# A fused two-layer graph network: the start of its first adjacency pass, the share of row reads, and the work between the passes

## The diff under test

Before the pass: x is loaded in five parts, and three adj tiles are requested behind the first two (four panels of 512 rows). DVE makes the statistics of these four panels, normalises two of them, and the pass begins; ACT normalises the others. The statistics of the other twelve panels are made on DVE between the first units, and their n0 on ACT. In the first pass one pair of two, not one of three, reads its transposed tile as "r" (60 such tiles, not 40). Between the passes the edge term is no longer added by DVE: `e_sum` is put in the last column of `g0` and the edge weights in the last row of `w_self`, so that the matmul with `w_self` adds it. The second normalisation goes to ACT. The maxima of the logits are taken in four quarters between the `n1L` of the panels. In all three normalisations of the whole x the 64 `bn_aggr` become eight operations on all blocks (`moments`).

```diff
+def moments(nc, ch, stats, mean, v, t):
+    ch.sync()
+    ch.mark(nc.vector.tensor_tensor(t, stats[:, :, 1], stats[:, :, 4], ALU.subtract))
+    ch.mark(nc.vector.tensor_tensor(v, stats[:, :, 2], stats[:, :, 5], ALU.add))
+    ch.mark(nc.vector.tensor_tensor(mean, stats[:, :, 1], stats[:, :, 4], ALU.add))
+    ch.sync()
+    ch.mark(nc.vector.tensor_tensor(t, t, t, ALU.mult))
+    ch.mark(nc.vector.tensor_scalar(v, v, 1.0 / P, EPS, ALU.mult, ALU.add))
+    ch.mark(nc.vector.tensor_scalar(mean, mean, 0.5, None, ALU.mult))
+    ch.sync()
+    ch.mark(nc.vector.scalar_tensor_tensor(out=v, in0=t, scalar=0.25, in1=v, op0=ALU.mult, op1=ALU.add))
...
+        X_PARTS = [(0, 2), (2, 4), (4, 8), (8, 12), (12, 16)]
+        EARLY = 4
+        EARLY_DVE = 2
...
+        def n0_scalar(act, p):
+            act.wait_ge(stats_ready, 1 if p < EARLY else 2)
+            for b in range(p * BPP, (p + 1) * BPP):
+                ins = nc.scalar.activation(g0[:, b, 0:P - 1], accT[:, b * P:(b + 1) * P - 1], ACT.Identity,
                                            bias=shift0[:, b:b + 1], scale=rstd[:, b:b + 1])
+            ins.then_inc(n0_ready_act, 1)
...
+        def stats_vector(v, ch, k):
+            v.wait_ge(x_in[k], 16)
+            for b in range(X_PARTS[k][0] * BPP, X_PARTS[k][1] * BPP):
+                ch.mark(nc.vector.bn_stats(stats[:, b, :], accT[:, b * P:(b + 1) * P]))
+
+        def rstd_vector(v, ch, first, end):
+            some = slice(first * BPP, end * BPP)
+            moments(nc, ch, stats[:, some, :], mv[:, some, 0], vpe[:, some], tmp[:, some])
+            rsqrt_steps(nc, ch, vpe[:, some], rstd[:, some], tmp[:, some])
...
-            if not u.diag and pairs % 3 == 1:
+            if not u.diag and pairs % 2 == 1:
                 u.tile_r = len(tiles)
                 tiles.append((u, "r"))
...
             def _(sp):
-                setup_sync(sp)
+                load_x(sp, 0)
+                load_x(sp, 1)
                 for t, (u, side) in enumerate(tiles):
+                    if 3 <= t < 6:
+                        load_x(sp, t - 1)
...
+                setup_loads(act)
+                split(units[0])
+                act.wait_ge(consts_done, CONSTS)
                 weights(0)
+                for p in range(EARLY_DVE, EARLY):
+                    n0_scalar(act, p)
+                split(units[1])
                 for u in units[2:]:
                     split(u)
+                    if 5 <= u.n < 5 + PANELS - EARLY:
+                        n0_scalar(act, u.n - 5 + EARLY)
...
                     if u.n + 1 < len(units):
                         split(units[u.n + 1])
+                    if u.n < 3:
+                        stats_vector(v, ch, u.n + 2)
+                    if u.n == 3:
+                        rstd_vector(v, ch, EARLY, PANELS)
+                    if u.n == 22:
+                        small_vector(v, ch)
...
-                for p in range(PANELS):
-                    act.wait_ge(n1_turned, p + 1)
-                    nc.scalar.activation(n1H[:, p * W:(p + 1) * W], bank[2 + p % 4][:], ACT.Copy).then_inc(n1H_done, 1)
+                act.wait_ge(shift1_ready, 1)
+                for p in range(PANELS + 1):
...
+                        for b in range(BPP):
+                            blk = p * BPP + b
+                            ins = nc.scalar.activation(nb[:, p % 4, b * P:(b + 1) * P], xn[:, blk, :], ACT.Identity,
+                                                       bias=shift1[:, blk:blk + 1], scale=rstd[:, blk:blk + 1])
...
-                ch.mark(nc.vector.tensor_tensor(e_sum[:], e_sum[:], e_cols[:], ALU.add))
+                nc.vector.tensor_tensor(g0[:, :, P - 1:P], e_sum[:].unsqueeze(2), e_cols[:].unsqueeze(2), ALU.add
+                                        ).then_inc(e_placed, 1)
...
-                        for b in range(q * BPP, (q + 1) * BPP):
-                            ch.mark(nc.vector.scalar_tensor_tensor(out=xn[:, b, :], in0=w_edge[:],
-                                                                   scalar=e_sum[:, b:b + 1], in1=xn[:, b, :],
-                                                                   op0=ALU.mult, op1=ALU.add))
...
-                for b in range(BLOCKS):
-                    ch.mark(nc.vector.bn_aggr(mv[:, b, :], stats2[:, b, :]))
+                moments(nc, ch, stats2, mv[:, :, 0], vpe[:], tmp[:])
...
+                for q in range(PANELS):
+                    v.wait_ge(n1H_done, q + 1)
+                    nc.vector.tensor_tensor(n1L[:, q * W:(q + 1) * W], bank[2 + q % 4][:],
+                                            n1H[:, q * W:(q + 1) * W].bitcast(F32), ALU.subtract).then_inc(n1L_done, 1)
+                    if q % 4 == 1 and q > 4:
+                        maxima(q // 4 - 1)
+                maxima(3)
...
             def _(pe):
+                pe.wait_ge(e_placed, 1)
+                pe.wait_ge(w_edge_in, 16)
...
-                for b in range(BLOCKS):
-                    ch.mark(nc.vector.bn_aggr(mv[:, b, :], stats3[:, b, :]))
+                moments(nc, ch, stats3, mv[:, :, 0], vpe[:], tmp[:])
```

More of the change, by code:

```diff
@@ L155, in program @@
         w_last = sbu("w_last", [P, P])
-        w_edge = sbu("w_edge", [P, P])
         bias0 = sbu("bias0", [P, P])
@@ L178, in program @@
             accT = sb("accT", [P, N])
[L179 to L182, removed]
             iwH = sb("iwH", [P, 2, 2, W], F32R)
@@ L188, in program @@
             w_last_self = sb("w_last_self", [P, P])
+            shift0 = sb("shift0", [P, BLOCKS])
+            stats = stats3
         with ExitStack() as st:
@@ L207, in program @@
                 cwT = sbv("cwT", [P, W])
+                shift1 = sbv("shift1", [P, BLOCKS])
                 sums_by_block = sbv("sums_by_block", [BLOCKS, P])
@@ L264, in program @@
         experts_in = sem("experts_in")
-        x_in = [sem(f"x_in{c}") for c in range(4)]
+        x_in = [sem(f"x_in{c}") for c in range(5)]
         ident_zero = sem("ident_zero")
@@ L276, in program, with load_x, setup_loads @@
         weights_done = sem("weights_done")
[L277 to L294, removed]
+        w_self_rest = sem("w_self_rest")
+        w_edge_in = sem("w_edge_in")
+        e_placed = sem("e_placed")
+        X_PARTS = [(0, 2), (2, 4), (4, 8), (8, 12), (12, 16)]
+        EARLY = 4
+        EARLY_DVE = 2
+        def load_x(sp, k):
+            first, end = X_PARTS[k]
+            sp.dma_start(accT[:, first * W:end * W].rearrange("p (b d) -> p b d", d=P),
+                         x[first * W:end * W, :].rearrange("(b p) d -> p b d", p=P)).then_inc(x_in[k], 16)
+        loads = [(w_self, w_gnn0[0:P, :]), (w_last_self, w_gnn0[P - 1, :].partition_broadcast(P)), (w_nbr, w_gnn0[P:2 * P, :]),
+                 (w_last, w_gnn0[2 * P - 1, :].partition_broadcast(P)),
+                 (bias0, bias_gnn0.partition_broadcast(P)), (bias1, bias_gnn1.partition_broadcast(P)),
+                 (w_l1, w_gnn1), (router, router_t), (gate, gate_w),
+                 (gate_row, gate_b.partition_broadcast(P)), (gate_row2, gate_bias.partition_broadcast(P)),
+                 (b1s0, b1_0), (b2s0, b2_0), (b1s1, b1_1), (b2s1, b2_1)]
+        def setup_loads(act):
             for dst, src in loads:
@@ L299, in setup_scalar, with n0_landed, small_scalar @@
                               ).then_inc(experts_in, 16)
[L300 to L303, removed]
+        def n0_scalar(act, p):
+            act.wait_ge(stats_ready, 1 if p < EARLY else 2)
+            for b in range(p * BPP, (p + 1) * BPP):
+                ins = nc.scalar.activation(g0[:, b, 0:P - 1], accT[:, b * P:(b + 1) * P - 1], ACT.Identity,
                                            bias=shift0[:, b:b + 1], scale=rstd[:, b:b + 1])
-                if b % BPP == BPP - 1:
-                    ins.then_inc(n0_ready_act, 1)
+            ins.then_inc(n0_ready_act, 1)
+        def n0_landed(eng, p):
+            if p < EARLY_DVE:
+                eng.wait_ge(n0_ready, p + 1)
+            else:
+                eng.wait_ge(n0_ready_act, p - EARLY_DVE + 1)
+        def small_scalar(act):
             act.wait_ge(small_in, 16 * len(loads))
@@ L309, in setup_scalar @@
             nc.scalar.activation(gateHL[:, 0:E], gate[:], ACT.Copy).then_inc(smallH_done, 1)
+        CONSTS = 7
         def setup_gpsimd(pool):
@@ L319, in setup_gpsimd @@
             nc.gpsimd.memset(scrap_p[:], 0.0).then_inc(consts_done, 1)
+            nc.gpsimd.memset(g0[:, :, P - 1:P], 1.0).then_inc(consts_done, 1)
             nc.gpsimd.memset(e_rows[:], 0.0).then_inc(consts_done, 1)
             nc.gpsimd.memset(e_cols[:], 0.0).then_inc(consts_done, 1)
-        def setup_vector(v):
-            ch = Chain(v, dve)
+        def stats_vector(v, ch, k):
+            v.wait_ge(x_in[k], 16)
+            for b in range(X_PARTS[k][0] * BPP, X_PARTS[k][1] * BPP):
+                ch.mark(nc.vector.bn_stats(stats[:, b, :], accT[:, b * P:(b + 1) * P]))
@@ new lines, in rstd_vector @@
+        def rstd_vector(v, ch, first, end):
```

(124 more changed lines are left out.)

## The computation

```python
x = x + gnn0(layernorm(x), adj)    # (n, adj @ n, einsum('ij,ji->i', adj, adj)) @ weight + bias
x = x + moe0(layernorm(x))         # 8 experts, softmax router, top 2, gelu
x = x + gnn1(layernorm(x), adj)    # d * (adj + I) * d @ (n @ weight) + bias, d = rsqrt(row sums)
x = x + moe1(layernorm(x))         # 8 experts, top 2, relu
def layernorm(x): return (x - mean(x)) / sqrt(var(x) + 1e-5)    # over the 128 features
```

## Where the time went without the edit

| what | us or share |
|---|---|
| median of 3 runs | 2630.0 (2628.25 to 2635.35) |
| the profiled execution, time / span | 2632.9 / 2631.1 |
| PE / DVE / ACT / POOL busy | 93% / 90% / 51% / 34% |
| mean granted TensorE clock (share of full) | 0.968 |
| DMA, mean over the span | 256 GB/s |

### Its profile

How to read it: one execution, slowest core, us unless ns; L and a number is a source line. 1 busy time by engine, 2 the same in 40 slices (tenths; PEclk the granted TensorE clock), 3 DMA queues, 4 the chain that set the end, 5 groups by cost and what they waited for, 6 DMA issues and landing times. The chain is left out here.

```text
span 2631.1 us, 36574 instructions
## 1 busy us (share of the span) xinstructions
PE 2435.8 (93%) x10845; PEld 1840.3 (70%) x10845; DVE 2369.9 (90%) x4684; ACT 1353.0 (51%) x1746; POOL 903.8 (34%) x559
## 2 busy tenths in 40 slices
PE   2999999999999999659994799999999999999998
PEld 2666766766676777557763677777777778777775
DVE  7888989999898998978889899999999999999997
ACT  3333433433333442138884666656666666666653
POOL 1999799797878775310005100000000000000000
PEclk9999999999999999659997899999999999999999
DMA  6888888888888783126552797777777777777751
GB/s 231 334 333 333 313 334 335 304 335 302 333 308 333 292 307 132 42 57 162 160 155 90 292 349 273 271 270 257 267 286 273 263 262 281 272 267 284 270 210 61
DMA packets 208757, 673.23 MB, mean 256 GB/s; under 512 B 15377, under 2 KB 118881, under 8 KB 137953
## 3 DMA queue, kind: packets, MB, share of 16 engines
q1 hardware_dynamic: 204482, 669.90, 70.6%
q10 hardware_dynamic: 4128, 1.61, 0.3%
HBM read 662.51 MB, written 8.95 MB: 255 GB/s over the span
## 5 line engine op out<-in xcount | busy, mean ns | idle before, releaser
L548 POOL TENSOR_TENSOR accP<-accP,prod 128x512 f32<-128x512 f32 x450 | 763.9, 1698 | 72.2 <-DVE e_rows L575 12.3
L1338 ACT ACTIVATE hi<-raw 128x1024 fp32r<-128x1024 f32 x512 | 538.4, 1059 | 322.8 <-PE bank L1545 312.4
L1386 DVE TENSOR_TENSOR lo<-raw,hi 128x1024 fp32r<-128x1024 f32 x512 | 607.7, 1218 | 64.7 <-ACT hi L1338 54.6
L484 ACT ACTIVATE hi<-raw 128x1024 fp32r<-128x1024 f32 x272 | 287.6, 1060 | 549.0 <-PE bank L648 534.7
L583 DVE TENSOR_TENSOR lo<-raw,hi 128x1024 fp32r<-128x1024 f32 x272 | 510.8, 1917 | 0.2 <-ACT hi L484 0.2
L654 PE MATMUL bank<-raw,g 128*128 128x512 f32 x960 | 433.1, 594 | 0.0
L575 DVE CUSTOM_DVE_ANT_0 prod<-bank,raw 128x512 f32<-128x512 f32 x544 | 343.5, 684 | 90.3 <-PE bank L618 84.7
L1543 PE MATMUL bank<-hi,gH 128*128 128x512 f32 x1024 | 401.0, 392 | 11.1 <-DVE lo L1386 11.0
L1544 PE MATMUL bank<-lo,gH 128*128 128x512 f32 x1024 | 399.7, 390 | 0.0
L1545 PE MATMUL bank<-hi,gL 128*128 128x512 f32 x1024 | 399.6, 390 | 0.0
L654 PEld LDWEIGHTS bank<-raw,g 128*128 128x128 f32 x960 | 177.0, 191 | 176.1 <-issue 173.0
(11 more groups left out here) (210 smaller groups left out, 3437.8 us busy)
## 6 DMA issues: line engine op xcount, KB each, us to landing
raw<-adj_tiles SPq DMA_DIRECT2D x512, 1024.0 KB, 5.3
cb<-c_dram SPq DMA_DIRECT2D x256, 256.0 KB, 5.5
raw<-adj_rows SPq DMA_DIRECT2D x40, 1024.0 KB, 7.0
bt<-x SPq DMA_DIRECT2D x16, 256.0 KB, 2.8
xb_dram<-xn SPq DMA_DIRECT2D x16, 256.0 KB, 2.3
nb<-xb_dram SPq DMA_DIRECT2D x16, 256.0 KB, 5.3
out<-oT SPq DMA_DIRECT2D x16, 256.0 KB, 2.5
stage<-w ACTq DMA_DIRECT2D x2, 512.0 KB, 15.8
```

Source lines behind the costliest of these rows:

```text
L484: nc.scalar.activation(hi[:, unit % HS, :], slot(u.tile_b)[:, h * HALF:(h + 1) * HALF], ACT.Copy).then_inc(hi_done, 1)
L548: nc.gpsimd.tensor_tensor(acc, old, prod[:, u.n % 2, m * W:(m + 1) * W], ALU.add).then_inc(acc_step, 1)
L1338: nc.scalar.activation(hi3[:, (2 * t + h) % 4, :], raw3[:, t % RING3, h * HALF:(h + 1) * HALF], ACT.Copy).then_inc(hi3_done, 1)
L1386: nc.vector.tensor_tensor(lo3[:, slot, :], raw3[:, t % RING3, h * HALF:(h + 1) * HALF], hi3[:, slot, :].bitcast(F32), ALU.subtract).then_i ...
```

## Forecast, written ahead of the run

PE was taken to bound the first pass, with DVE and POOL close behind, and x1 once the edge term left DVE. Savings of 27 + 15 + 16 + 11 + 5 = 74 us gave 2556 us, range 2535 to 2584.

## Measured

Change in run time: -2.5%.

The changed kernel takes 2564.0 us (median of 4 runs, 2560.9 to 2564.5) against 2629.2 us: a ratio of 0.9745, 95% interval 0.9728 to 0.9762, 65 us less. The profiled execution spans 2562.7 us, 68.4 us less than the one of before, whose own time (2632.9 us) lay 3.7 us above the median.

The account below looks back on a forecast made before the run.

Parts of the forecast that it names:

- The start: Before the pass: first split product at about 22 us, not 50.7; of 29 us about 14 given back, 15 left.
- 14 of 29 us: Between the first units: 48 blocks of statistics and a second rsqrt chain on DVE give back about 14 of 29 us.
- The row tiles: First pass: 20 further row tiles take 38 us of transposes off PE; 27 us counted as saved.
- that discount: First pass: 27 of 38 us counted, for DVE and POOL's little room and more tiles asked for in less time.
- The way to slower: First pass: if 335 GB/s is the DMA's ceiling, 60 us more, about 2643 us; slower given 0.04 in all.
- 16 + 11 + 5: x1 without the edge term saves 16 us, less work behind the last logits 11, moments instead of aggregation 5.
- 38 were estimated for PE: x1 between the passes: PE binds with 4 transposes and 16 matmul passes a panel, 38 us in place of 54.
- the length of the n1 stage: Between the passes: claimed unchanged, PE at half clock and ACT needing about as long as DVE did.

## Review

### Why the prediction was right in direction and size, and which term it missed

The change makes the kernel 65 us faster (2629 to 2564 us), and 68 us lie open in the profiled executions: 15 us from the earlier start of the first pass, 21.5 us from the 20 further row tiles, 32 us from the work between the passes. Forecast were 74 us, to 2556 us. The term that was mis-sized is the one of the row tiles; the main cause of what is missing there is that POOL was already as full as PE.

- **The start, forecast 15 us: 14.9, in part by luck.** The prediction let the first split product come at 22 us, not 50.7, and DVE give back 14 of 29 us through the statistics put between the first units. It came at 25.2 us, as ACT issues weight loads until 19.2 and then loads a table; DVE's lead fell from 27.7 us at the first unit to 12.5 at the fifth. With the new start and the old 40 row tiles the lead over the kernel before was 12.9 us at the fifth unit, 17.9 at the thirteenth and 14.9 at the end of the pass. So the sum came out, but its terms did not, and why the lead rose and fell again stays open.

- **The row tiles, forecast 27 us: 19.5, the step that failed.** Reading 20 more transposed tiles from memory (row tiles) takes 38 us of transposes off PE; the prediction counted 27 of them, saying that DVE and POOL had little more room. The direction of that discount was right, its size was not. The row that it names has POOL busy for 253 of 300 us. But that window holds two changes of group (the units of the first pass run in eight groups, one for each two panels of rows), where POOL idles for 24 us, and it counts as idle the 0.15 us between two adds that depend on each other. In a stretch without such a change POOL was full already before: 64 adds of 1.71 us are 109 of 117 us, and the gaps 9. So PE, at 7.35 us a unit, and POOL, at 7.3, stood level. The runs show it from both sides: with all adds the step from 40 to 60 row tiles is worth 19.5 us, with half of POOL's adds left out 36.6 us.

- **Where the rest is lost.** With the row tiles alone put back to 40, the profiled pass is 21.5 us longer than in the changed kernel, and the whole profiled execution 19.4. In the first and longest group (31 units) the relief hardly shows: from the thirteenth unit on a unit still takes 7.30 us, and DVE waits for POOL. In the third to the sixth group units take 7.0 to 7.1 us between the changes, as with half the adds left out (7.05); POOL makes 3.75 to 3.83 adds a unit there where 4 fall due, and so falls behind. At the first six changes of group PE then idles for 10.1 us in all (4.6 us at the first), and for 0.7 with half the adds left out. That these waits are POOL's arrears fits, as they are longest behind the longest groups, but no run was made for it; the granted clock differs too, as it fell to its lower level for 3.4 us at each of these six changes, and with half the adds left out at three of them.

- **Who holds POOL up.** An add takes 1.28 us where no subtraction of DVE runs beside it, and 2.1 where it starts beside one, as about half of them do; that is 1.70 on average. The subtraction, of two operands in SBUF, itself grows from 1.22 us alone to about 2.0 on average; with half the adds it took 1.50 us. The Trainium skill, "SBUF — State Buffer", section "Who interferes with whom", says that a VectorE instruction with two SBUF inputs contends with a GpSimd instruction that reads SBUF, through a read interface that the two share; the durations in these traces agree. With two of the four products of a unit cut to an eighth of their columns (products read one operand from PSUM), the kernel took 2558.2 us, at most 5.9 us less, and DVE then waited 27.5 us instead of 7.0 in the stretch of 117 us for POOL: it is POOL's chain that paces there, not DVE's. Taking the subtraction itself off DVE was not tried.

- **The way to slower, DMA at a ceiling of 335 GB/s: not so.** The prediction gave a slower kernel 4% and named this as the strongest way, doubted since tiles came at 420 GB/s early on. After the change 66 us ran at 383 GB/s, and half of each row tile left out of the loads, 31 MB in all, moved the time by 0.7 us. The plateau was the pace of the units.

- **Between the passes, forecast 16 + 11 + 5: measured 14.6 + 10.8 + 6.2.** These are read from the two traces; no run put one of them back alone. x1 with the edge term off DVE runs at 2.2 us a panel, with DVE waiting for PE at each, and its statistics are done in 35.4 us from the first panel (38 were estimated for PE), 18.9 us less than before. But 4.3 us are lost ahead of it, which the prediction put at nothing: PE now waits until the edge sums stand in the last column. The maxima taken in quarters gave 10.8 us; the moments, which are seven operations on all blocks and not eight, 3.0 and 3.2 us; that ACT's normalisation would keep the length of the n1 stage held to 0.3 us.

The timeline of PE at that wait, in the changed kernel:

```profile
994.33 1.97 PE L925 MATMUL bank<-ident,g 128*128 128x128 f32 x8 [2.75 <-DVE g L840]
996.14 0.79 PE L937 MATMUL bank<-w_nbr,accT 128*128 128x128 f32 x2
...
1000.34 0.39 PE L937 MATMUL bank<-w_nbr,accT 128*128 128x128 f32 x2
```

PE idles for 2.75 us, and the same two matmuls take 0.63 to 0.79 us until about 1000 us and 0.39 from then on: the granted clock was at its lower level (1.2 of 2.4 GHz) in the records from 993.3 to 1000.1 us. The traces tell the two parts of the loss apart. From the last output of the pass to the first panel of x1 it took 4.45 us before, and 8.7 in the changed kernel. In three other runs with this stage the clock was low for only 3.4 us there, and it took 7.3 to 7.4 us (the row tiles put back to 40; that, and half of POOL's adds left out; the products shortened); in the two others it was low for 6.8 us, and it took 8.3 and 8.5. So the longer stretch at the lower clock is about 1 us of the 4.3, and the wait, with what is left of the low clock, the rest.

### What to carry to other kernels

Before an engine is relieved, look in a steady stretch, not in a long window, for the engine behind it: busy time plus the short gaps of a dependent chain is its pace, and a busy share of 84% over a window that holds starts and ends of groups can hide a full engine. Then look at several stretches, as an engine that may fall behind by a buffer or two shows its pace only where the buffers are full. Two level engines need both to be relieved: here 38 us of TensorE work was worth 19.5 us with GpSimd as it was and 36.6 us with half its adds gone. Long chains of tiny operations put between others or merged came out in full (17.0 us, 16 counted); work moved from ahead of the pass to between its first units gave back more than half of the lead at first (27.7 us at the first unit, 12.5 at the fifth).

### What the runs showed of the hardware

- A POOL add of 128x512 f32 took 1.28 us with no DVE subtraction (of 128x1024, both operands in SBUF) beside it, and 2.1 where it started beside one. The subtraction took 1.22 us alone and about 2.2 where adds ran beside nearly all of it. The first add of the pass came beside DVE's products; the two behind it came beside the pair of subtractions of the last line:

```profile
42.13 1.29 POOL L586 TENSOR_TENSOR accP<-prod 128x512 f32<-128x512 f32 x1 [15.76 <-DVE e_rows L614]
43.57 4.29 POOL L586 TENSOR_TENSOR accP<-accP,prod 128x512 f32<-128x512 f32 x2
```

```profile
43.19 3.52 DVE L622 TENSOR_TENSOR lo<-raw,hi 128x1024 fp32r<-128x1024 f32 x2
```

- Tiles of 1 MB came to one core at 383 GB/s over 66 us, with a DMA share of 0.98, while all engines ran.
- PE's busy time did not tell which engine paced: it was 117.0 of 117 us with 7.05, 7.30 and 7.35 us a unit alike; what DVE waited for told it.
